# Attention sums and heads transposed in 32 x 32 blocks on VectorE, batch 1's residual and token shift computed by matmul, and a new order of the instructions

**Trace summary.** One profiled execution on the slowest core, in us unless ns is written; L12 is line 12 of the kernel. 1 busy time (PEld: TensorE's weight loads), 2 busy tenths in 40 slices (PEclk: granted clock), 3 DMA queues, 4 the chain that ended last, 5 costly groups with the idle time before them and its releaser, 6 DMA issues.

```text
span 65.3 us, 1727 instructions; the slowest of 8 cores (64.5 to 65.3 us)
## 1 busy us (share of the span) xinstructions
PE 58.3 (89%) x574; PEld 41.0 (63%) x574; DVE 45.2 (69%) x209; ACT 33.4 (51%) x79; POOL 34.4 (53%) x73
## 2 busy tenths in 40 slices
PE   4996989999996999999999999997799999989900
PEld 1331777768763867667666778644478977869700
DVE  0062479599679797987979453979379985992450
ACT  5300026582769567787567759292254094484200
POOL 4008990509930084948655674899604666454200
PEclk9999999999999999999999999999999999999999
DMA  0875999950000000000000000000000000004022
GB/s 0 190 194 163 318 286 182 316 202 0 15 3 3 3 0 3 10 0 8 5 3 15 3 0 3 0 0 0 10 0 0 0 0 0 0 0 144 26 80 80
DMA packets 2697, 3.70 MB, mean 57 GB/s; under 512 B 320, under 2 KB 1536, under 8 KB 2688
## 3 DMA queue, kind: packets, MB, share of 16 engines
q1 hardware_dynamic: 2688, 3.58, 19.3%
HBM read 3.02 MB, written 0.52 MB: 54 GB/s over the span
## 4 chain that ended last, share of the span: by engine, by line
PE 63%; DMA 9%; POOL 9%; DVE 7%; ACT 4%; issue 3%; SPq 3%
PE ps L248 14%; PE ps L212 13%; PE ps L206 10%; DMA weight_k<-w_k 9%; PE ps L309 6%; PE ps L256 5%; PE ps L353 4%; POOL probs L1013 4%; POOL probs L1016 3%; PE ps L336 3%; PE ps L321 3%; ACT probs L619 2%; PE ps L295 2%; DVE mix_k L876 2%; DVE result L908 1%
## 5 line engine op out<-in xcount | busy, mean ns | idle before, releaser
L795 DVE CUSTOM_DVE_ANT_0 masked<-ps,mask 128x192 bf16<-128x192 f32 x64 | 18.5, 353 | 3.5 <-issue 2.8
L1013 POOL TENSOR_SCALAR_AFFINE_SELECT probs<-probs 128x256 f32<-128x256 f32 (+2 forms) x16 | 8.8, 550 | 10.4 <-ACT probs L612 8.6
L248 PE MATMUL ps<-k_rows,q_rows 32*128 32x192 f32 x128 | 11.5, 344 | 0.4
L256 PE MATMUL ps<-q_rows,k_rows 32*128 32x192 f32 x128 | 11.5, 346 | 0.0
L248 PEld LDWEIGHTS ps<-k_rows,q_rows 32*128 32x128 f32 x128 | 8.4, 184 | 3.7 <-issue 2.1
L612 ACT ACTIVATE probs<-ps 128x384 f32<-128x384 f32 x20 | 8.6, 490 | 3.1 <-PE ps L256 3.0
L256 PEld LDWEIGHTS ps<-q_rows,k_rows 32*128 32x128 f32 x128 | 8.2, 184 | 0.8 <-issue 0.8
L1016 POOL TENSOR_SCALAR_AFFINE_SELECT probs<-probs 128x256 f32<-128x256 f32 (+2 forms) x16 | 8.3, 518 | 0.0
L309 PE MATMUL ps<-probs,v_aug 128*32 128x192 f32 x128 | 6.4, 330 | 0.7 <-POOL probs L1016 0.7
L371 PE MATMUL ps<-const-bfloat16-1.0 128*128 128x512 bf16 x14 | 5.2, 550 | 0.8 <-PEq L1180 0.8
L619 ACT ACTIVATE probs<-ps 128x768 f32<-128x768 f32 x6 | 4.5, 808 | 2.4 <-PE ps L256 2.4
(11 more groups left out here) (78 smaller groups left out, 109.9 us busy)
## 6 DMA issues: line engine op xcount, KB each, us to landing
x_in<-x SPq DMA_DIRECT2D x2, 256.0 KB, 4.3
ctx_in<-ctx_t SPq DMA_DIRECT2D x2, 256.0 KB, 5.4
out<-result SPq DMA_DIRECT2D x4, 128.0 KB, 2.1
weight_q<-w_q SPq DMA_DIRECT2D x2, 128.0 KB, 5.3
weight_v<-w_v SPq DMA_DIRECT2D x1, 256.0 KB, 6.3
weight_o<-w_o SPq DMA_DIRECT2D x1, 256.0 KB, 7.4
weight_kf<-w_kf SPq DMA_DIRECT2D x1, 256.0 KB, 7.6
weight_r<-w_r SPq DMA_DIRECT2D x1, 256.0 KB, 7.6
```

The source lines that it names most:

```text
L248: return nc.tensor.matmul(score_bank(h, l)[:, c * BAND:(c + 1) * BAND], q_rows[b][lane, f, e, c * P:(c + 1) * P], k_rows[b][lane, f, e, c ...
L256: return nc.tensor.matmul(shifted_bank(x, l)[:, c * BAND:(c + 1) * BAND], k_rows[b][lane, f, e, c * P:(c + 1) * P], q_rows[b][lane, f, e, ...
L795: last = nc.vector.tensor_tensor_reduce(out=masked[:, h % 2, l, c, :], in0=score_bank(h, l)[:, c * BAND:(c + 1) * BAND], in1=mask[:, c, :] ...
L1013: nc.gpsimd.affine_select(out=tile[:, :, 0:first], in_=tile[:, :, 0:first], compare_op=ALU.is_ge, fill=fill, base=HALF if c == 0 else 0, p ...
```

**Timings so far.**

| | before |
|---|---|
| time, median of 3 | 67.03 us (66.96 to 67.12) |
| the profiled execution: its own time | 67.12 us |
| its span in the profile | 65.3 us (cores 64.5 to 65.3) |
| PE (TensorE matmul) busy | 58.3 us, 89% of the span |
| PEld (weight load, overlaps PE) busy | 41.0 us, 63% |
| DVE (VectorE) busy | 45.2 us, 69% |
| ACT (ScalarE) busy | 33.4 us, 51% |
| POOL (GpSimd) busy | 34.4 us, 53% |
| the chain that ended last, by engine | PE 63%, DMA 9%, POOL 9%, DVE 7%, ACT 4% |
| granted TensorE clock | full in all 40 slices of the span |

**Computes.**

```python
def _L0_xattn_ref(query, key, value, Wq, bq, Wk, bk, Wv, bv, Wo, bo):
    q = _heads(query @ Wq.T + bq)
    k = _heads(key @ Wk.T + bk)
    v = _heads(value @ Wv.T + bv)
    scores = jnp.einsum('bhqd,bhkd->bhqk', q, k) / np.sqrt(D_HEAD).astype(np.float32)
    local = jnp.abs(idx[:, None] - idx[None, :]) <= WINDOW // 2      # WINDOW = 128
    scores = jnp.where(local[None, None, :, :], scores, -jnp.inf)
    attn = jax.nn.softmax(scores, axis=-1)
    ctx = jnp.einsum('bhqk,bhkd->bhqd', attn, v)
    ctx = ctx.transpose(0, 2, 1, 3).reshape(B, S, D_MODEL)
    return ctx @ Wo.T + bo

def _reference_tuple_inner(x, W_r, W_k, W_v, mu_r, mu_k):
    x_prev = jnp.concatenate([jnp.zeros((B, 1, C), x.dtype), x[:, :-1, :]], axis=1)
    xr = mu_r * x + (1.0 - mu_r) * x_prev
    xk = mu_k * x + (1.0 - mu_k) * x_prev
    r = jax.nn.sigmoid(jnp.einsum('btc,dc->btd', xr, W_r))
    k = jnp.einsum('btc,dc->btd', xk, W_k)
    return r * jnp.einsum('btc,dc->btd', jnp.square(jax.nn.relu(k)), W_v)

x = x + jnp.tanh(g_xattn[0]) * _L0_xattn_ref(_layernorm(x), ctx_1024, ctx_1024, ...)
x = x + jnp.tanh(g_ffn[0]) * _L0_ffn_ref(_layernorm(x), ...)
```

**Change tried.** The change has these parts:
- TensorE's transposes of the heads and of the attention result are gone (`heads_transposed`, `att_transposed`). In their place VectorE transposes within blocks of 32 x 32: once while it reads the sums out of PSUM (`sums_out_by_block`, all eight groups), once on the divided heads (`att_out_by_block`). The copies `sums_out` and `att_out`, most of them ScalarE's, are gone with them.
- The value bias is no longer added to the attention result. `project_bias` multiplies it with the output projection once, and `bias_out` adds that to the output bias.
- For batch 1 the values are scaled by the gate, `residual` on TensorE adds x and bias into the projection's PSUM bank with an identity matmul, and statistics and normalisation read x2 from PSUM. A copy to SBUF (`x2_out`) is made for the last addition.
- For batch 1 one matmul with a matrix of shifts gives both x_prev and x - x_prev in PSUM, in place of the transposes of x2n, their copy and the subtraction; `x_prev_out` copies x_prev to SBUF.
- GpSimd's addition of epsilon to the variance moves to VectorE. Batch 1's first normalisation moves to ScalarE.
- In the first half of the program the key projections of batch 1 stand ahead of the transposes of its x. The order of all engines and the choice of PSUM banks are new.

```diff
+    SUMMED = (1,)
+    SHIFTED = (1,)
...
+            def project_bias():
+                pe.wait_ge(cols_loaded, 16)
+                pe.wait_ge(w_loaded["o"], 16)
+                for f in range(FC):
+                    last = nc.tensor.matmul(bank(BIAS_BANK)[:, 0:D], cols[:, BV + f:BV + f + 1].to_broadcast([P, P]),
+                                            w["o"][:, f, :], start=(f == 0), stop=(f == FC - 1))
+                last.then_inc(bias_ready, 1)
+            def residual(b, c):
+                pe.wait_ge(ident_done, 2)
+                pe.wait_ge(bias_added, b + 1)
+                nc.tensor.matmul(bank(O_BANK[b][c])[:, 0:D], ident[:], x_bias[b][:, c, :], start=True, stop=False)
             def project_out(b, c, f):
                 pe.wait_ge(w_loaded["o"], 16)
                 pe.wait_ge(att_done[b][f], 1)
                 last = nc.tensor.matmul(bank(O_BANK[b][c])[:, 0:D], att[b][:, f, c * P:(c + 1) * P], w["o"][:, f, :],
-                                        start=(f == 0), stop=(f == FC - 1))
+                                        start=(f == 0 and b not in SUMMED), stop=(f == FC - 1))
                 if f == FC - 1:
                     last.then_inc(o_ready, 1)
             def x2_transposed(b, c):
                 pe.wait_ge(x2n_done, C * b + c + 1)
+                pe.wait_ge(consts_done, 1)
                 for f in range(FC):
-                    last = nc.tensor.transpose(bank(X2T_BANK[b][c])[:, f * P:(f + 1) * P],
-                                               x2n[b][:, c, f * P:(f + 1) * P], ident[:])
+                    if b not in SHIFTED:
+                        last = nc.tensor.transpose(bank(X2T_BANK[b][c])[:, f * P:(f + 1) * P],
+                                                   x2n[b][:, c, f * P:(f + 1) * P], ident[:])
+                        continue
+                    to = bank(X2T_BANK[b][c])[:, f * FC * P:(f + 1) * FC * P].rearrange("p (k t) -> p k t", k=2)
+                    here = slice(f * P, (f + 1) * P)
+                    last = nc.tensor.matmul(to, x2n[b][:, c, here], shifts[:, :, 0:P], start=True, stop=True)
+                    if c > 0:
+                        last = nc.tensor.matmul(to[:, :, 0], x2n[b][:, c - 1, here], shifts[:, :, P],
+                                                start=False, stop=True, skip_group_check=True)
                 last.then_inc(x2t_ready, 1)
...
             queries(0, 1)
+            scores_whole(0)
             pe.wait_ge(k_placed[0][0][1], 1)
-            scores_whole(0)
-
+            keys(1, 0)
+            pe.wait_ge(q_placed[0][1][0], 1)
+            pe.wait_ge(q_placed[0][1][1], 1)
             pe.wait_ge(k_placed[0][1][0], 1)
             pe.wait_ge(k_placed[0][1][1], 1)
-            keys(1, 0)
-            values(0, 0)
+            pe.wait_ge(max_done, 1)
+            scores_whole(1)
             pe.wait_ge(max_done, 2)
...
+            keys(1, 1)
             pe.wait_ge(k_placed[1][0][0], 1)
             pe.wait_ge(k_placed[1][0][1], 1)
-            pe.wait_ge(v_copied[0][0], 1)
-            x_transposed(1)
             max_transposed(0)
...
+            values(0, 0)
             pe.wait_ge(max_done, 6)
-            scores_whole(2)
-            max_transposed(1)
-            queries(1, 0)
-
-            pe.wait_ge(maxt_done[1], 1)
+            project_bias()
             pe.wait_ge(k_placed[1][1][0], 1)
             pe.wait_ge(k_placed[1][1][1], 1)
-            pe.wait_ge(max_done, 9)
+            pe.wait_ge(maxt_done[0], 1)
+            scores_whole(2)
+            pe.wait_ge(v_copied[0][0], 1)
+            max_transposed(1)
+            x_transposed(1)
+            pe.wait_ge(bo_all_done, 1)
+            values(0, 1)
...
+            pe.wait_ge(exp_done, 21)
+            project_out(0, 0, 0)
+            project_out(0, 1, 0)
+            project_out(0, 0, 1)
             pe.wait_ge(maxt_done[6], 1)
-            values(1, 1)
-
-            pe.wait_ge(exp_done, 21)
-            att_transposed(0, 0)
             max_transposed(7)
-            att_transposed(0, 1)
-
+            pe.wait_ge(heads_t_done[2], 1)
             pe.wait_ge(exp_done, 22)
             shifted_whole(6)
-
-            pe.wait_ge(v_copied[1][1], 1)
-            project_out(0, 0, 0)
-            project_out(0, 0, 1)
-            project_out(0, 1, 0)
             project_out(0, 1, 1)
             pe.wait_ge(maxt_done[7], 1)
+            over_keys(4)
             pe.wait_ge(exp_done, 23)
-            pe.wait_ge(x2_done, 1)
+            over_keys(5)
+            pe.wait_ge(exp_done, 24)
+            x2_transposed(0, 0)
+            pe.wait_ge(heads_t_done[4], 1)
+            pe.wait_ge(x2_done, 2)
             shifted_whole(7)
...
+            pe.wait_ge(heads_t_done[5], 1)
+            residual(1, 0)
+            residual(1, 1)
+            over_keys(6)
+            project_out(1, 0, 0)
+            project_out(1, 1, 0)
+            pe.wait_ge(exp_done, 25)
+            ffn_keys(0, 0)
+            pe.wait_ge(exp_done, 26)
+            over_keys(7)
+            pe.wait_ge(relu_done, 1)
+            x2_transposed(0, 1)
+            pe.wait_ge(heads_t_done[6], 1)
+            ffn_gate(0, 0)
             pe.wait_ge(x2t_done[0][0], 1)
...
+            ffn_values(0, 0)
             project_out(1, 0, 1)
             project_out(1, 1, 1)
-            ffn_keys(0, 0)
+            ffn_keys(0, 1)
+            pe.wait_ge(x2t_done[0][1], 1)
+            ffn_gate(0, 1)
+            pe.wait_ge(heads_t_done[7], 1)
+            x2_transposed(1, 0)
             pe.wait_ge(tanh_done, 1)
...
+            ffn_values(0, 1)
             x2_transposed(1, 1)
+            pe.wait_ge(y_done, 1)
+            ffn_keys(1, 0)
             pe.wait_ge(relu_done, 2)
-            ffn_values(0, 1)
-
-            pe.wait_ge(x2t_done[1][0], 1)
-            ffn_keys(1, 0)
             ffn_gate(1, 0)
-            pe.wait_ge(y_done, 1)
+            pe.wait_ge(y_done, 2)
             ffn_keys(1, 1)
-            pe.wait_ge(x2t_done[1][1], 1)
+            pe.wait_ge(ln_stats[1], 4)
+            pe.wait_ge(x2_copied[1][1], 1)
             ffn_gate(1, 1)
-            pe.wait_ge(tanh_done, 2)
+            pe.wait_ge(relu_done, 4)
             ffn_values(1, 0)
-            pe.wait_ge(y_done, 2)
+            pe.wait_ge(x2_copied[1][0], 1)
             ffn_values(1, 1)
...
+            def x_normalised(b, c):
+                act.wait_ge(ln_shift, b + 1)
+                nc.scalar.activation(xn[b][:, c, :], x_in[b][:, c, :], ACT.Identity, bias=shift[b][:, c:c + 1],
+                                     scale=rstd[b][:, c:c + 1]).then_inc(xn_done[b][c], 1)
...
+            def x2_out(b, c):
+                act.wait_ge(x2n_done, C * b + c + 1)
+                nc.scalar.activation(x2[b][:, c, :], bank(O_BANK[b][c])[:, 0:D], ACT.Copy).then_inc(x2_copied[b][c], 1)
+            def x_prev_out(b, c):
+                act.wait_ge(x2t_ready, C * b + c + 1)
+                before = bank(X2T_BANK[b][c]).rearrange("p (f k t) -> p f k t", f=FC, k=2)[:, :, 0, :]
+                nc.scalar.activation(x_prev[b][:, :, c * P:(c + 1) * P], before, ACT.Copy).then_inc(x_prev_done[b][c], 1)
...
             def values_out(b, c):
                 dve.wait_ge(v_ready, C * b + c + 1)
-                nc.vector.tensor_copy(v_aug[b][:, c, :, 0:DH],
-                                      bank(V_BANK[b][c])[:, 0:D].rearrange("p (h d) -> p h d", d=DH)
-                                      ).then_inc(v_copied[b][c], 1)
+                dve.wait_ge(gate_done, 1)
+                source = bank(V_BANK[b][c])[:, 0:D].rearrange("p (h d) -> p h d", d=DH)
+                if b in SUMMED:
+                    last = nc.vector.tensor_scalar(v_aug[b][:, c, :, 0:DH], source, gate[:, 0:1], None, ALU.mult)
+                else:
+                    last = nc.vector.tensor_copy(v_aug[b][:, c, :, 0:DH], source)
+                last.then_inc(v_copied[b][c], 1)
...
+            def bias_out():
+                dve.wait_ge(rows_loaded, 16)
+                dve.wait_ge(bias_ready, 1)
+                nc.vector.tensor_tensor(bo_all[:], bank(BIAS_BANK)[:, 0:D], rows[:, 2:2 + D],
+                                        ALU.add).then_inc(bo_all_done, 1)
+            def sums_out_by_block(n):
                 dve.wait_ge(pv_done, n + 1)
...
+                nc.vector.transpose(heads_t[:, n], bank(PV_BANK[n])[:, 0:T]).then_inc(heads_t_done[n], 1)
+            def pair_of(b, f):
+                g = PER_BATCH * b + PARITIES * f
+                return heads_t[:, g:g + PARITIES].rearrange("q e (k r) -> q e k r", r=PAD)
+            def inv_by_block(b, f):
+                return inv_sum[b][:, f].rearrange("q (e k) -> q e k", e=PARITIES)
+            def inverse_sums_by_block(b, f):
+                for e in range(PARITIES):
+                    dve.wait_ge(heads_t_done[PER_BATCH * b + PARITIES * f + e], 1)
+                nc.vector.reciprocal(inv_by_block(b, f), pair_of(b, f)[:, :, :, DH]).then_inc(inv_done, 1)
```

(186 more changed lines are left out.)

255 lines of the change are left out of this document (78 added, 177 removed).

**Outcome.** New time over old: 1.1152, so slower.

| | before | after |
|---|---|---|
| time, median (12 runs each) | 67.32 us | 74.88 us (74.56 to 75.61) |
| ratio to before, 95% interval | | 1.1152 (1.1115 to 1.1189) |
| the profiled execution: its own time | 67.12 us | 75.23 us |
| its span in the profile | 65.3 us | 73.2 us (cores 71.0 to 73.2) |
| PE busy | 58.3 us | 60.7 us |

The runs of before are those of the kernel before beside the changed one. The forecast was 65.4 us, so the sign was wrong.

What follows compares the result with a forecast made beforehand. TensorE was taken to bound the kernel from 28 to 56 us. Its stream was to shorten by 1.3 us and stalls by 0.3 us: 67.03 - 1.3 - 0.3 = 65.4 us, between 64.4 and 66.8 us.

Steps and rivals of the forecast that it cites:

- the sign: Whole kernel: the change was forecast to make it faster, with a chance of 0.83, against 0.12 for slower.
- that nothing counts but the length of TensorE's stream: From 28 to 56 us TensorE bounds the kernel, so only its stream's length matters; 1.3 us were to come off.
- the three stretches that it names: Between 28 and 56 us: TensorE's matmuls nearly always busy, while VectorE is idle for 1.1, 2.5 and 0.95 us.
- The rival that was named: Block transposes between maxima and feed-forward mixes cost double a copy; TensorE waits 2 us more: 67.5 us; slower had chance 0.12.
- about 1 us more on VectorE: VectorE's added readings, 3.7 us at a copy's price, less work removed, leave it about 1 us busier, within idle time.
- The sum: TensorE's stream: 2.64 us removed less 0.86, 0.42 and 0.05 us added, net 1.3 us; with 0.3 us stalls, 65.4 us.
- 24 transposes, 2.64 us: Removed from TensorE: 16 transposes of the heads, 1.76 us, and 8 of the attention result, 0.88 us.
- the bias: Value bias product on TensorE: two added matmuls of 256 columns at 0.215 us each, 0.43 us.
- the residual: Batch 1's residual on TensorE: two added matmuls of 256 columns at 0.215 us each, 0.43 us.
- the shift with its corrections: Batch 1's x_prev and step: four matmuls replacing half-width transposes, 0.42 us more, plus two one-column corrections, 0.05 us.
- the fewer stalls: Batch 1's path from sums to x2n loses two waits for TensorE and the residual: 0.3 us gained at the end.
- exponents did not all come sooner: ScalarE is relieved of nine readings, so its exponents were to come sooner; no size given.

**Why the prediction was wrong.**

**The main cause of the measured outcome is one line of GpSimd's order.** The change moved `limits()`, which fills the constants, from ahead of all bands (GpSimd's zeroing of what lies outside the attention window) to behind the band of group 3, and TensorE's first product with the values waits for it. TensorE idled for 5.4 us, and then ran for some 5 us at the lower clock. With `limits()` moved back alone, the time fell from 74.88 us to 67.61 us, 0.5% above the kernel before. A like move made in the kernel before alone, to behind the band of group 2, took that from 67.34 us to 72.59 us. Of the 7.3 us about 5 are the wait, and 2.3 us are the clock: with the wait filled by matmuls that compute nothing the kernel took 72.59 us, at full clock. Filling the shift matrices ahead of the same signal is 1.45 us of GpSimd's work in that wait; what the move would have cost without it was not measured.

**The step that failed first: that nothing counts but the length of TensorE's stream.** The forecast took TensorE's stream before, which had hardly a hole in the three stretches that it names (5.80 of 6 us busy, 6.00 of 6, 5.00 of 5), for one that would stay so in another order. Between these stretches it was busy 9.95 of 11 us:

```profile
40.00:46.00 6.00, 5.23 (x75) 3.21 (x74) 4.99 (x14) 3.32 (x7) 5.03 (x11) 1.00 0.00 0
46.00:51.00 5.00, 4.72 (x38) 3.66 (x39) 3.73 (x13) 1.96 (x5) 1.92 (x4) 1.00 0.01 3
```

Which waits end last is a property of the order, and the order was new on all engines. For each instruction that was moved later, the question was who waits for it. In the code of the two kernels, though not in the excerpt of the diff above, the signal of the constants could be followed: `over_keys` waits for it; it comes behind `in_window(3, 0)`; that needs exponents of scores which TensorE computes just ahead of `over_keys(0)`. That is a chain from TensorE over ScalarE and GpSimd back to TensorE, with nothing else to do for TensorE in it. By durations of the trace before it was: 0.49 us for each of the last lanes' exponents, four steps of the band from 0.42 to 0.64 us for group 3, 1.04 us for the ones, and 0.29 us for each of the three new fills, if they cost what the same operation did on the identity. That makes an estimate of some 4 us on GpSimd alone, behind the exponents.

**The rival that was named was not the one that came.** It had TensorE wait for VectorE, with block transposes at double a copy's price. In the trace of the changed kernel they cost 436 ns out of PSUM and 430 ns from SBUF, where a copy out of PSUM took 412 ns before:

```profile
L861 DVE STREAM_TRANSPOSE heads_t<-ps 128x256 f32<-128x256 f32 x8 | 3.3, 436 | 7.0 <-PE ps L323 7.0
L885 DVE STREAM_TRANSPOSE att<-heads 128x256 f32<-128x256 f32 x4 | 1.7, 430 | 0.1
```

This term of the forecast, about 1 us more on VectorE, nearly held: VectorE was busy 45.7 us after and 45.2 us before. The engine that stopped TensorE was GpSimd, which the forecast did not look at.

**The sum was mis-sized too.** Even with the hole away the kernel took 67.61 us, above the range of the forecast, which ended at 66.8 us. The sum priced each new matmul of 256 columns at 0.215 us, from 0.86 us for "x4". That x4 is two matmuls: the row is that of `values`, which issues one for each of two feature halves, and each fp32 product stands in the trace as two records. A transpose of 128 columns stands as one record of 0.11 us. The counts of the kernel before show it: the first line is that of four calls of `values`, eight matmuls; the second that of the 16 transposes of the heads.

```profile
L212 PE MATMUL ps<-weight_v,ctx_in 128*128 128x256 f32 x16 | 4.3, 392 | 0.0
L321 PE MATMUL ps<-ident,heads_t 128*128 128x128 f32 x16 | 2.5, 280 | 0.4 <-ACT heads_t L624 0.4
```

So a product of 256 columns costs 0.43 us, four times a transpose, and not twice. The page "FP8 and Floating Point Precision" of the Trainium skill, in "TensorE Precision Notes", says that true FP32 takes four passes through the array. An estimate from that page, 256 columns x 4 passes with one column to a cycle at the full 2.4 GHz, is 0.43 us, and the trace agrees with 0.86 us for two. That a column takes about a cycle is seen in the 25 bf16 matmuls of 512 columns that filled the wait: they took 5.64 us, 0.23 us each.

The terms then come out so. Removed: 24 transposes, 2.64 us by the forecast's rows, which stand. Added: 0.86 us for the bias (forecast 0.43; the trace with the constants early has `15.83 0.86 PE ps L334 x4` for its two matmuls), by the same price 0.86 us for the residual (0.43), and about 1.2 us for the shift with its corrections (0.47), the last by TensorE's busy time with the shift and without it. That is 2.9 us against 2.6 us removed: nothing is gained. The busy time says so more strongly. In 51 us from the first scores on, TensorE was busy 48.74 us before, and 49.67 us in the change with its constants early, 0.9 us more, where the forecast had 1.3 us less. The terms account for 0.3 us of this; the other 0.6 us were not traced to an instruction.

**Where it was right, and what stays open.** From the start of the first scores to the end of the last matmul TensorE took 50.9 us both before and in the change with its constants early. The stream got 0.9 us longer, and its holes 0.9 us shorter: 51 - 48.74 = 2.3 us idle before, 51 - 49.67 = 1.3 us after. So with the hole away TensorE's stream does nearly set the end, and the fewer stalls, which the forecast put at 0.3 us, came to 0.9 us over the whole stretch. But exponents did not all come sooner, as it said: those of group 6 began 39.22 - 11.21 = 28.0 us after the first scores before, and 39.96 - 10.82 = 29.1 us in the change with its constants early; the rest of the program behind them was 1.2 us shorter. Which of the reordered instructions did either is not shown.

The shift by matmul adds 1.2 us to TensorE and takes a copy and a subtraction off the path. Undone in the change with its constants early, it changed nothing (ratio to before 1.0050 without and 1.0053 with it). Leaving out the product for the value bias gave 1.2 us, of which only about 0.4 us lie within the cores' spans. The time outside the spans is 1.7 us without this product, 1.8 to 1.9 us in the kernel before, and 2.3 to 2.9 us in the change with its constants early; why was not found. By the longest span alone that kernel would be 0.4 us ahead of the kernel before (medians 65.1 and 65.5 us), and it loses 0.7 us outside. An attempt to win time by computing the last scores sooner, with the output projection behind them, made the kernel 2% slower still.

**What to carry to other kernels.**

When a change reorders several engines, list the signals whose sender was moved later, and follow each from the engine that waits for it back to what the sender must do first. If that path runs through the waiting engine's own recent output, and nothing else stands in that engine's order meanwhile, it is a hole of the full round trip, however busy the engine looked before. Constants that need no input belong ahead of the first data-dependent work of their engine. A signal of its own for each would also have let the products go ahead of the shift matrices; no run here tried it. To price a matmul from a trace, divide by the matmuls that the program issues and not by the count of records.

**What the runs showed of the hardware.**

- In the changed kernel TensorE idled for 5.4 us. The granted clock was 0.81 over that stretch and 0.57 over the next 5.6 us, so most of that at the lower level (1.2 GHz of 2.4). The kernel before with late constants had an idle time of 3.9 us, a clock of 0.85 in it, and 0.50 in the 4 us behind it. With the wait of the changed kernel filled by bf16 matmuls of ones, the clock was 1.00 in both of its stretches. The Trainium skill, "TensorE: Matmul & The Clock Gate", "What's actually happening", gives 1.2 GHz for an idle array and 2.4 GHz for a busy one, and the traces agree: 32 records took 2.79 us behind the idle time, and 1.51 us without it.
- An idle time of 5.4 us cost 7.3 us, about a third more than its length: filled, so that the clock stayed full, it cost 5.0 us. Behind it the first 32 records took 1.28 us more than at the full clock.
- VectorE's block transpose of 128 x 256 in fp32 cost nearly what a copy does: 436 ns from PSUM and 430 ns from SBUF, where a copy from PSUM took 412 ns.
